# Graph stage of a graph-layer and mixture-of-experts kernel: folded weights, one more pipeline stage, and elementwise work moved from GpSimd to VectorE

### Which function is being tuned?

```python
def gnn(x, adj, gamma, beta, W_self, W_neigh):      # x comes in layernormed
    xn = layernorm(x) * gamma + beta
    s_out, s_in = rsqrt(adj.sum(1)), rsqrt(adj.sum(2))     # 0 where a sum is 0
    L = eye - s_out[:, :, None] * adj * s_in[:, None, :]
    return softplus(xn @ W_self + (L @ xn) @ W_neigh)
def ffn(x, Wg, bg, bias, W1, b1, W2, b2):           # x comes in layernormed
    logits = x @ Wg + bg + bias                     # 8 experts
    w = softmax(top_k(logits, 2))                   # the two best experts of a token
    return sum over both of w * (relu(x @ W1[e] + b1[e]) @ W2[e] + b2[e])
x = x + gnn(layernorm(x), adj, ...)
x = x + ffn(layernorm(x), ...)
```

### What does the change do?

The affine of the first layernorm is folded into the weights: W_cat = [W_self + W_neigh, W_neigh] is scaled by gamma, with a row for beta, and one product with the transposed normalised rows gives both halves, in two halves of the graph. The neighbour half, scaled by ScalarE as it leaves PSUM, is what adj multiplies, and its result is transposed back (`turn_back`) rather than multiplied by W_neigh. The gate multiplies the transposed raw rows x1 by centred weights, and the scale and bias are applied to the logits by VectorE. GpSimd keeps the scatter and one addition of token numbers; its affine (`affine`), the residual (`add_over`, `residual`) and the shares (`weights`) are gone or on VectorE. Softplus is max(pre, 0) + ln(1 + exp(-|pre|)). The second normalised rows, plus one, are made by VectorE; ScalarE casts them to f16. VectorE's and ScalarE's pipelines are six graphs deep, TensorE's five. The core of the diff:

```diff
-            def affine(g):            # GpSimd; so are add_over, residual, weights
-                pool.tensor_tensor(xn_s[g.par][:], u_rows[g.par][:], per_tile(gamma_b[:], D),
-                                   ALU.mult).then_inc(ug_ready, 1)
-                pool.tensor_tensor(xn_s[g.par][:], xn_s[g.par][:], per_tile(beta_b[:], D),
-                                   ALU.add).then_inc(xn_ready, 1)
-            def add_over(g):
-                pool.tensor_tensor(xr_s[g.par][:], xr_s[g.par][:], over[g.par][:], ALU.add).then_inc(over_added, 1)
-            def residual(g):
-                pool.tensor_tensor(pay[g.par][:, :, 0:D], sp[g.par][:], xr_s[g.par][:], ALU.add).then_inc(x1_ready, 1)
+            def count_tokens(g):
+                pool.tensor_tensor(pay[g.par][:, :, TOKEN].bitcast(I32), pay[g.par][:, :, TOKEN].bitcast(I32), step4[:],
+                                   ALU.add).then_inc(token_ready, 1)
...
+            def parts_out(g, half):                                  # ScalarE
+                both = (bank_p, bank_g)[half][:].rearrange("p (t k d) -> p t k d", t=2, k=2)
+                act.activation(p_s[g.par][:].rearrange("p (t d) -> p t d", t=T)[:, 2 * half:2 * half + 2, :],
+                               both[:, :, 0, :], ACT.Copy)
+                for k in range(2):
+                    t = 2 * half + k
+                    last = act.activation(sv[g.par][:, t, :], both[:, k, 1, :], ACT.Copy,
                                           scale=s_deg[g.par][:, 0, t:t + 1])
+                last.then_inc(v_ready, 1)
...
-                for t in range(T):                                   # second_normalise, ScalarE
-                    last = act.activation(x2[g.par][:, t, :], pay[g.par][:, t, 0:D], ACT.Identity,
-                                          bias=norm2[g.par][:, 0, t:t + 1], scale=norm2[g.par][:, 1, t:t + 1])
-                act.activation(parts_of(pay[g.par][:])[:, :, 0:D], x2[g.par][:], ACT.Identity,
-                               bias=1.0).then_inc(lead_ready, 1)
+                act.activation(parts_of(pay[g.par][:])[:, :, 0:D], x2[g.par][:], ACT.Copy).then_inc(lead_ready, 1)
...
-                dve.tensor_scalar(pre_c[g.par][:], pre[g.par][:], BOUND, None, ALU.min)
-                dve.tensor_scalar(over[g.par][:].rearrange("p t d -> p (t d)"), pre[g.par][:], BOUND, 0.0,
-                                  ALU.subtract, ALU.max).then_inc(pre_ready, 1)
+                dve.tensor_scalar(soft[g.par][:].bitcast(I32), pre[g.par][:].bitcast(I32), 0x7FFFFFFF, None,
+                                  ALU.bitwise_and).then_inc(abs_ready, 1)
+                dve.scalar_tensor_tensor(out=xo[g.par][:], in0=pre[g.par][:], scalar=0.0,
+                                         in1=xr_s[g.par][:].rearrange("p t d -> p (t d)"),
+                                         op0=ALU.max, op1=ALU.add).then_inc(xo_ready, 1)
+            def first_sum(g):
+                dve.tensor_tensor(pay[g.par][:, :, 0:D], soft[g.par][:].rearrange("p (t d) -> p t d", t=T),
+                                  xo[g.par][:].rearrange("p (t d) -> p t d", t=T), ALU.add).then_inc(x1_ready, 1)
...
+            def second_normalise(g):
+                dve.wait_ge(norm2_ready, g.n + 1)
+                after(dve, lead_ready, g.n - 1)
+                for t in range(T):
+                    last = dve.tensor_scalar(x2[g.par][:, t, :], pay[g.par][:, t, 0:D], norm2[g.par][:, 1, t:t + 1],
+                                             norm2[g.par][:, 0, t:t + 1], ALU.mult, ALU.add)
+                last.then_inc(x2_ready, 1)
...
-            def graphs(g0, g1, g2, g3, g4):                          # VectorE
+            def graphs(g0, g1, g2, g3, g4, g5):
                 if g4:
+                    product_out(g4)
+                weave(g5 and second_root(g5), g3 and scale_rows(g3))
+                if g5:
+                    second_normalise(g5)
+                if g4:
+                    combine(g4)
+                weave(g5 and choose(g5), g1 and normalise(g1))
+                if g5:
+                    split(g5)
                 if g2:
+                    degrees(g2)
+                if g4:
+                    first_sum(g4)
+                weave(g4 and second_norm(g4), g0 and statistics(g0))
+                weave(g5 and place(g5), g5 and share(g5))
...
+            def own_and_neighbours(g, half):                         # TensorE, for own_part and neighbour_part
+                for k in range(2):
+                    t = 2 * half + k
+                    last_mm = pe.matmul((bank_p, bank_g)[half][:, k * 2 * D:(k + 1) * 2 * D],
+                                        u_t[g.par][:, t * P:(t + 1) * P], w_fold[:], start=True, stop=True)
+                last_mm.then_inc(v_made, 1)
+            def turn_back(g):
+                pe.wait_ge(g_t_ready, g.n + 1)
+                for t in range(T):
+                    last = pe.transpose(bank_z[:, t * P:(t + 1) * P], g_t[g.par][:, t * P:(t + 1) * P], ident[:])
+                last.then_inc(g_made, 1)
...
-                pe.matmul(logits_p, one_row[:], gate_bias[:].rearrange("p t e -> p (t e)"), start=True, stop=False,
-                          skip_group_check=True)
```

More of the change, by code:

```diff
@@ L113, in gnn_moe_kernel @@
         xr_s = pair_of("xr_s", [P, T, D])
-        sxn = pair_of("sxn", [P, T, D])
-        z_t = pair_of("z_t", [P, 1, T * P])
+        sv = pair_of("sv", [P, T, D])
+        g_t = pair_of("g_t", [P, T * P])
         st = pair_of("st", [P, T, 6])
@@ L129, in gnn_moe_kernel @@
         pre = pair_of("pre", [P, T * D])
-        pre_c = pair_of("pre_c", [P, T * D])
-        over = pair_of("over", [P, T, D])
-        sp = pair_of("sp", [P, T, D])
+        soft = pair_of("soft", [P, T * D])
+        xo = pair_of("xo", [P, T * D])
         pay = pair_of("pay", [P, T, ROW])
@@ L144, in gnn_moe_kernel @@
         m4 = pair_of("m4", [P, 6, T])
[L145 to L146 removed]
+        gap2 = pair_of("gap2", [P, 2, T])
+        e8 = pair_of("e8", [P, 2, T])
+        w4 = pair_of("w4", [P, 3, T])
         pick = pair_of("pick", [P, T, NPAIR], BF16)
@@ L367, in load_again, with load @@
             def load_again(g):
-                after(sp_e, x1_ready, g.n - 1)
+                after(sp_e, xo_ready, g.n - 1)
                 sp_e.dma_start(xr_s[g.par][:], x_v[g.n]).then_inc(xr_in[g.par], 16)
-            def load(g0, g1):
+            def load(g0, g1, g2, g3):
                 if g0:
                     load_graph(g0)
-                if g1:
-                    load_again(g1)
+                if g3:
+                    load_again(g3)
             def load_rest(i):
                 if i == 0:
[L380 to L383, removed]
+                    for dst, src in ((gamma_c[:], gamma.unsqueeze(1)), (beta_c[:], beta.unsqueeze(1)),
+                                     (w_self_s[:], w_self), (w_cat[:, D:2 * D], w_neigh), (w_gate_s[:], w_gate),
+                                     (gate_in[:, 0, :], b_gate.partition_broadcast(P)),
+                                     (gate_in[:, 1, :], bias_gate.partition_broadcast(P))):
                         sp_e.dma_start(dst, src).then_inc(consts_in, 16)
@@ L392, in load_rest @@
                     sp_e.dma_start(sorted_rows[DUMMY:DUMMY + P, :], blank_rows[:]).then_inc(pads_out, 16)
-            pipeline(sp_e, B, 2, load, between=load_rest)
+            pipeline(sp_e, B, 4, load, between=load_rest)
             sp_e.wait_ge(tab_ready, 2)
@@ L534, in scatter, with graphs @@
                         pay[g.par][:, t, :], None).then_inc(scattered[g.par], 16)
[L536 to L551, removed]
+            def graphs(g0):
+                count_tokens(g0)
+                scatter(g0)
             constants()
-            pool.wait_ge(consts_in, 16 * 7)
-            pipeline(pool, B, 4, graphs, between=between)
+            pool.wait_ge(pool_c, POOL_ALL)
+            pool.wait_ge(dve_c, DVE_PEAK)
+            pool.partition_all_reduce(peak_all[:], peak2[:], P, RMAX).then_inc(peak_ready, 1)
+            pipeline(pool, B, 1, graphs)
             for n in range(TILES):
@@ L614, in p_out, with u_out @@
[L614 to L617, removed]
+            def u_out(g):
+                act.wait_ge(u_t_made, g.n + 1)
+                after(act, v_made, 2 * (g.n - 1))
+                act.activation(u_t[g.par][:], bank_x[:], ACT.Identity, bias=1.0).then_inc(u_t_ready, 1)
+            def parts_out(g, half):
+                act.wait_ge(v_made, 2 * g.n + half + 1)
+                act.wait_ge(sdeg_ready, g.n + 1)
+                if half == 0:
+                    after(act, pre_ready, g.n - 1)
+                    after(act, product_made, g.n - 1)
+                both = (bank_p, bank_g)[half][:].rearrange("p (t k d) -> p t k d", t=2, k=2)
[4 more added lines that the diff above has]
+                    last = act.activation(sv[g.par][:, t, :], both[:, k, 1, :], ACT.Copy,
+                                          scale=s_deg[g.par][:, 0, t:t + 1])
```

(180 more changed lines are left out.)

220 lines of the change are left out of this document (80 added, 140 removed).

### What does the profiler show before the change?

How to read it: one execution, slowest core, us unless ns; L and a number is a source line. 1 busy time by engine, 2 the same in 40 slices (tenths; PEclk the granted TensorE clock), 3 DMA queues, 4 the chain that set the end, 5 groups by cost and what they waited for, 6 DMA issues and landing times.

```text
span 540.6 us, 13817 instructions
## 1 busy us (share of the span) xinstructions
PE 402.1 (74%) x3753; PEld 318.7 (59%) x3753; DVE 419.5 (78%) x1556; ACT 348.5 (64%) x872; POOL 277.0 (51%) x459
## 2 busy tenths in 40 slices
PE   2798557766867877697697671349998899999991
PEld 2325435644754665476365540348888888888880
DVE  2438798779768877977887779639998899999991
ACT  4616576666666666566666552049888889888880
POOL 6303146655744665575456646605555555555552
PEclk9959698588678768867877685559999999999996
DMA  7920334144233413333311100144555533433300
GB/s 227 311 76 10 108 117 138 62 135 137 86 111 116 152 52 132 131 88 108 125 50 43 58 20 21 60 137 123 152 181 172 154 112 104 117 102 76 76 17 1
DMA packets 51156, 56.74 MB, mean 105 GB/s; under 512 B 5904, under 2 KB 39338, under 8 KB 51125
## 3 DMA queue, kind: packets, MB, share of 16 engines
q1 hardware_dynamic: 45110, 43.67, 26.9%
q0 software_dynamic: 6016, 12.74, 6.8%
HBM read 39.80 MB, written 18.41 MB: 108 GB/s over the span
## 4 chain that ended last, share of the span: by engine, by line
PE 36%; DVE 29%; issue 16%; SPq 10%; DMA 3%; ACT 3%; POOL 1%; DVEq 1%; POOLq 0%; ACTq 0%
PE bank_g L1094 5%; PE bank_l L1111 5%; PE bank_a L1211 3%; PE bank_a L1213 3%; PE bank_a L1212 3%; DVE ky L861 3%; PE bank_x L1102 2%; DVE u_rows L772 2%; SPq L412 2%; DVE z_t L799 2%; SPq L391 2%; DVE st L823 2%; SPq L409 2%; SPq L413 2%; DVE st L753 2%
## 5 line engine op out<-in xcount | busy, mean ns | idle before, releaser
L559 POOL DMA_INDIRECT out_dram<-yo,rows_in x92 | 90.4, 982 | 89.7 <-DVE yo L1027 70.3
L532 POOL DMA_INDIRECT sorted_rows<-pay,slot x64 | 65.4, 1022 | 27.2 <-issue 14.6
L717 ACT ACTIVATE w_two<-w_all 128x768 f16 x92 | 77.7, 845 | 0.8 <-issue 0.2
L1014 DVE SCALAR_TENSOR_TENSOR hl<-bank_a,hh 128x512 f16<-128x512 f32 x92 | 62.6, 681 | 8.8 <-ACT hh L712 8.7
L1211 PE MATMUL bank_a<-xt,w_two 128*128 128x128 f16 x368 | 67.4, 221 | 1.4 <-ACT w_two L717 1.4
L1094 PE MATMUL bank_g<-w_neigh_s,z_t 128*128 128x128 f32 x128 | 27.7, 384 | 53.6 <-DVE z_t L799 53.6
L1079 PE MATMUL bank_z<-adj_t,sxn 128*128 128x512 f32 x128 | 67.5, 676 | 0.0
L1212 PE MATMUL bank_a<-xt,w_two 128*128 128x128 f16 x368 | 67.4, 221 | 0.0
L1213 PE MATMUL bank_a<-xt,w_two 128*128 128x128 f16 x368 | 67.4, 221 | 0.0
L712 ACT ACTIVATE hh<-bank_a 128x512 f16<-128x512 f32 x92 | 54.9, 597 | 18.7 <-PE bank_a L1213 16.8
L1062 PE MATMUL bank_a<-ident,adj_s 128*128 128x128 f32 x256 | 48.7, 328 | 15.4 <-DMA adj_s<-in_adj_dram 10.0
(11 more groups left out here) (234 smaller groups left out, 1356.1 us busy)
## 6 DMA issues: line engine op xcount, KB each, us to landing
adj_s<-in_adj_dram SPq DMA_DIRECT2D x16, 1024.0 KB, 6.5
rows_in<-sorted_rows SPq DMA_DIRECT2D x92, 130.0 KB, 2.1
x_s<-in_x_dram SPq DMA_DIRECT2D x16, 256.0 KB, 2.9
xr_s<-in_x_dram SPq DMA_DIRECT2D x16, 256.0 KB, 2.7
sorted_rows<-blank_rows SPq DMA_DIRECT2D x29, 130.0 KB
out_dram<-yo,rows_in POOLq DMA_INDIRECT x92
w1f<-in_L_ffn_W_dram SPq DMA_DIRECT2D x1, 1024.0 KB
sorted_rows<-pay,slot POOLq DMA_INDIRECT x64, 2.6
```

What stands on the lines that cost most here:

```text
L532: pool.indirect_dma_start(sorted_rows[:, :], bass.IndirectOffsetOnAxis(ap=slot[g.par][:, t:t + 1], axis=0), pay[g.par][:, t, :], None).the ...
L559: pool.indirect_dma_start(out_rows, bass.IndirectOffsetOnAxis(ap=rows_in[:, n % RING, TOKEN:TOKEN + 1].bitcast(I32), axis=0), yo[n % U][:] ...
L717: act.activation(w_two[g.out][:, 1, 0:ACT_PARTS].rearrange("p i h -> p (i h)"), w_all[:, bass.ds(e, 1), 0:ACT_PARTS, :].rearrange("p e i h ...
L1014: dve.scalar_tensor_tensor(out=hl[g.par][:], in0=bank_h[g.par][:], scalar=0.0, in1=hh[g.par][:], op0=ALU.max, op1=ALU.subtract).then_inc(h ...
```

### How fast was the old version?

| | |
|---|---|
| time before, median of 3 | 541.58 us (535.51 to 543.36) |
| profiled execution, its time / its span | 542.37 us / 540.6 us |
| busy in the span: TensorE, VectorE, ScalarE, GpSimd | 402.1, 419.5, 348.5, 277.0 us |
| busy in the 50 us from 200 us: TensorE, VectorE, ScalarE, GpSimd | 36.85, 41.95, 32.30, 27.75 us |
| granted TensorE clock, 200 to 250 us / 400 to 540 us | 0.80 / 0.97 |
| last scatter of the graph stage lands, by the chain of waits | 354 us |

### Did it help?

The kernel now needs 9.3% less time.

The kernel after took 487.03 us (median of 4 runs, 485.16 to 489.64) against 538.75 us for the kernel before beside it: a ratio of 0.907, 95% interval 0.902 to 0.912, so 9% faster. The prediction was 506 us in a range of 480 to 532. Ratios leave out runs over 1.5% above the fastest of their kernel, which count as slow, and the profiled execution of the kernel before, 542.4 us, was on the slow side, so the two traces differ by 54.0 us where the medians differ by 51.7.

What follows compares the result with a forecast made beforehand. VectorE was taken as the bound: 15.6 - 4 + 2.8 = 14.4 us, plus 1.2 of gaps, 15.6 a round. Saving 42 us less 7 of drain gave 541.6 - 35 = 507; predicted 506 us, range 480 to 532.

Steps and rivals of the forecast that it cites:

- VectorE bounds the round, and part of its time is stalls: Graph stage: VectorE busy 15.6 us of an 18.6 us round, some 4 us of it held up by four GpSimd passes.
- VectorE takes on 2.8 us of work: VectorE per round: first_sum, xo, second normalisation (1.0) and small steps (0.8), less the dropped second clamp (0.4): plus 2.8 us.
- Most of VectorE's waits for TensorE go by the new order: VectorE's waits for neighbour_part and the gate, 3.1 us a round, mostly go because both products start earlier.
- A round of 15.6 us, 42 us saved: Graph stage: a round falls from 18.6 to 15.6 us, 3 us over some 14 rounds, 42 us saved.
- Seven us lost in one more round of drain: End of the graph stage: the deeper pipeline adds one more round of drain, costing 7 us.
- The expert stage unchanged: Expert stage: the forecast sum has no term for it.
- The strongest way to the other side: TensorE, with new hand-overs and clock 0.80, bounds at 18.5 us a round; drain and later start add 10: 552 us.

### Why was the prediction right, and where it was off?

The main cause: the kernel got faster because GpSimd no longer streams 128x512 tiles beside VectorE. In the trace of the kernel before, each of the 52 passes of about 1.27 us from 60 to 300 us holds one operation of VectorE until the pass ends, and the hold counts as busy time: a subtraction of 4 elements took 1105 ns on average before and 162 ns after. With four passes of no use put beside the kernel after, it took 528.6 us against 487.0, though nothing waited for them: 41.5 of the 51.7 us were gone again. With the four passes taken out of the kernel before, its order of work kept and the residual addition moved to VectorE, it took 486.2 us (540.4 before). That variant does less than the real kernel: it leaves out gamma and beta of the first layernorm and the part of softplus above 40, and a hand-over through GpSimd goes with the passes.

Point by point:

- **VectorE bounds the round, and part of its time is stalls.** Right. The stalls were put at about 4 us a round; by the kernel before without the passes they were 3.76. But the busy time that this was taken from, 15.6 us a round, came from the busiest 50 us of the graph stage; over the 15 rounds it was 14.66, in a round of 18.31 us and not 18.6.
- **VectorE takes on 2.8 us of work.** Measured less: busy time went from 14.66 to 13.17 us a round, so some 2.3 us were added, if all of the 3.76 us went. The two new passes over 128x512 took 0.69 and 0.68 us, as expected. The second normalisation was put at 1.0 us, and that came out: its four operations of 0.35 us overlap and take 1.10 us together, and with them back on ScalarE VectorE's busy time was 1.00 us a round less. So it is the small steps that weigh less than thought.
- **Most of VectorE's waits for TensorE go by the new order.** They did go (from 3.65 to 1.97 us idle a round, of which about 1 us is the new wait for a scatter to land; 1.2 us of gaps were expected). But this is no main cause: the kernel before without the passes kept 3.22 us of idle time and reached the same time, since its VectorE had less to do (11.59 us a round against 13.17). What the new order gave, the work moved to VectorE took back. It had less to do because that variant leaves out work that the real kernel has to do somewhere; the change does it in the folded weights and in the other form of softplus.
- **A round of 15.6 us, 42 us saved.** It was 15.14 us; over 15 rounds 47.6 us came back. That the round came so near is in part luck: VectorE's need was forecast 1.2 us too high (14.4 against 13.17, from the starting figure and the small steps) and the gaps 0.8 too low (1.2 against 1.97).
- **Seven us lost in one more round of drain.** This step was wrong: the end of the graph stage, from the last copy out of bank_z to the first load of sorted rows, got shorter, 32.3 us against 35.9. The pipeline is a stage deeper, but that copy moved from the third graph of five to the fifth of six on VectorE, so one round follows it where two did; and the first copy comes at 45 us in both, behind the folding of the experts' weights, so the deeper pipeline costs nothing at the start.
- **The expert stage unchanged.** Its code is the same, yet it took 182.0 us against 185.2, at a clock of 0.95 in both. The kernel before without the passes took 185.6 us there, so it isn't they. The cause stays open.
- **The strongest way to the other side**, TensorE as the bound at its clock of 0.80, didn't come about. In the rounds its clock rose from 0.77 to 0.87, it was busy 11.5 us a round (13.7 were expected), and VectorE hardly waited for it. With the useless passes put in, VectorE was busy 47.2 of 50 us at a clock of 0.80, so there the clock was not what set the round. The danger was real, though: in the kernel before with one pass left, TensorE was busy 44.5 of 50 us at a clock of 0.69 (150 to 200 us), and the kernel took 503.5 us. No run isolates what the clock adds.

The part of the change that moves the second normalised rows from ScalarE to VectorE costs time: with them on ScalarE the kernel took 478.1 us, 9 us less than 487.0. VectorE is the busiest engine in the round, and these four operations are about 1.0 us of it, while ScalarE had room (10.0 of 15.14 us busy). The round fell by only 0.58 us: VectorE also waits for the scatter of two graphs earlier to land, since the row tile has two buffers, and landings are 30.7% of the chain of waits of the rounds. A third buffer was not tried.

### What carries over to other kernels?

When a VectorE instruction on a few elements takes over a microsecond, look what GpSimd runs at that moment: work "offloaded" to GpSimd can cost the bounding VectorE most of its own duration (here some 0.95 us for each pass of 1.27 us), where VectorE would do the same addition in 0.69 us. Compare min and median of one line's durations before believing a busy share. And before a large reordering, try the kernel with the suspected passes taken out, even if its result is then incomplete: here that variant took 486.2 us beside 487.0 for the whole change.

### What was not expected of the hardware?

- Short hold-ups fall on single operations and count as busy time: the 4-element subtraction had 161 ns at least and 1234 ns in the median over its 16 executions, so "busy 78%" of the kernel before held 3.76 us of standing still in each round of 18.31.
- A `tensor_scalar` with one 128x128 tile and two columns of scalars was held too (335 ns in the median and up to 1432 before; at most 474 after), not only operations with two tile inputs.
- GpSimd issuing its four indirect DMAs (0.96 us each) held VectorE only briefly. In the kernel after the absolute value of 128x512 (L753), 0.43 us at least, took 0.67 us in seven rounds, each time when it began 0.52 us after such an issue did, and other `tensor_scalar` operations were up to 0.24 us longer beside one. GpSimd, then VectorE, the kernel after:

```profile
154.65 0.96 POOL L494 DMA_INDIRECT sorted_rows<-pay,slot  x1 [0.30 <-issue]
```

```profile
155.16 0.67 DVE L753 TENSOR_SCALAR soft<-pre 128x512 int32<-128x512 int32 x1
```

- The last part of a scatter landed 6.4 to 7.2 us after its issue in three rounds of the kernel after (155.92 6.40, 171.10 7.10 and 186.98 7.15 in the chain of waits), against 2.5 us in the median. The load of adj (1 MB) was issued at 171.11 us, beside the second of them; that the two collide is argued from this, not tested.
